# A two-layer graph attention kernel: scores issued two units ahead, and the mix products issued among the score products

### What is the reference?

```python
def _gat_layer(h, adj, W, b):              # twice, with W0, b0 and W1, b1
    att = jnp.matmul(h, h.T) / jnp.sqrt(e)
    A = jnp.where(adj > 0, att, NEG)       # adj here is a fixed block pattern
...
    A = jax.nn.softmax(A, axis=1)
    A = A * 0.5
    A = A.at[d, d].add(0.5)
...
    h_new = jnp.matmul(h, W.T) + b
    return jax.nn.relu(jnp.matmul(A, h_new))

h = jnp.maximum(_layernorm(x), 0.0)
x = x + _L0_gnn_ref(h, adj, ...)           # the two attention layers
h = jnp.maximum(_layernorm(x), 0.0)
x = x + _L1_gnn_ref(h, adj, ...)           # (adj + I), normalised by degrees, @ h @ W.T + b
```

### Which lines change?

The scores of two units are issued before the loop, and in the loop the mix of unit g and the scores of unit g+2 are issued as one sequence: mix product, score product, six times, and then two mix products. The sequence starts behind all waits of both: `exp_ready` for the PSUM buffer of the scores, `prob_ready`, `acc_kept` and `feat_ready` for the mix. The last two units of a layer have a mix alone. The number of products is as before.

```diff
-            def scores(L, g):
-                wait(pe, exp_ready[L], g - 1)
-                if L == 0 and g < UNITS and g % 2 == 0:
-                    pe.wait_ge(low_ready, g // 2 + 1)
-                unit_scores(g // UNITS, g % UNITS).then_inc(scores_ready[L], 3 if L == 1 and g == 2 else 1)
...
+            def mix_step(b, u, buf, i):
+
+                h, t = i // RT, i % RT
+                first, last = u == 0 and h == 0, u == UNITS - 1 and h == 1
+                return nc.tensor.matmul(pAcc[:, t // 2, (t % 2) * W:(t % 2 + 1) * W],
+                                        prob[:, buf, h, t * P:(t + 1) * P], feat[:, 2 * u + h, :],
+                                        start=(first and t % 2 == 0), stop=(last and t % 2 == 1), skip_group_check=True)
+
+            def score_step(b, u, i):
+
+                rows = slice(b * BW, (b + 1) * BW)
+                h, part = i // 3, i % 3
+                cols = slice((2 * u + h) * P, (2 * u + h + 1) * P)
+                return nc.tensor.matmul(pS[:, u % 2, h, :], (high, high, low)[part][:, cols], (high, low, high)[part][:, rows],
+                                        start=(part == 0), stop=(part == 2))
+
+            def wait_for_mix(L, g):
+                b, u = g // UNITS, g % UNITS
+                pe.wait_ge(prob_ready[L], g + 1)
                 if u == 0:
                     wait(pe, acc_kept[L], b)
                 if b == 0 and u % 2 == 0:
                     pe.wait_ge(feat_ready[L], u // 2 + 1)
...
+            def mix(L, b, u, buf):
+                wait_for_mix(L, b * UNITS + u)
+                for i in range(8):
+                    mm = mix_step(b, u, buf, i)
                 mm.then_inc(prob_used[L], 1)
+
+            def wait_for_scores(L, g):
+                wait(pe, exp_ready[L], g - 1)
+                if L == 0 and g < UNITS and g % 2 == 0:
+                    pe.wait_ge(low_ready, g // 2 + 1)
+
+            def scores(L, g):
+                wait_for_scores(L, g)
+                unit_scores(g // UNITS, g % UNITS).then_inc(scores_ready[L], 1)
+
+            def mix_among_scores(L, g):
+
+                b, u = g // UNITS, g % UNITS
+                wait_for_scores(L, g + 2)
+                wait_for_mix(L, g)
+                for i in range(8):
+                    mixed_mm = mix_step(b, u, u % 2, i)
+                    if i < 6:
+                        score_mm = score_step((g + 2) // UNITS, (g + 2) % UNITS, i)
+                    if i == 5:
+                        score_mm.then_inc(scores_ready[L], 3 if L == 1 and g == 0 else 1)
+                mixed_mm.then_inc(prob_used[L], 1)
...
             def attention(L):
                 if L == 0:
                     scores(L, 0)
-                if L == 0:
                     pe.wait_ge(w_low_ready, 2)
                     make_feat(0, 0)
+                    scores(L, 1)
                 for b in range(NB):
                     for u in range(UNITS):
                         g = b * UNITS + u
-                        if g + 1 < NB * UNITS and (L == 0 or g > 0):
-                            scores(L, g + 1)
...
-                        mix(L, b, u, u % 2)
+                        if g + 2 < NB * UNITS:
+                            mix_among_scores(L, g)
+                        else:
+                            mix(L, b, u, u % 2)
```

More of the change, by code:

```diff
@@ L989, in first_scores @@
                 unit_scores(0, g).then_inc(early_scores, 1)
-            def scores(L, g):
-                wait(pe, exp_ready[L], g - 1)
-                if L == 0 and g < UNITS and g % 2 == 0:
-                    pe.wait_ge(low_ready, g // 2 + 1)
-                unit_scores(g // UNITS, g % UNITS).then_inc(scores_ready[L], 3 if L == 1 and g == 2 else 1)
-            def mix(L, b, u, buf):
-                pe.wait_ge(prob_ready[L], b * UNITS + u + 1)
+            def mix_step(b, u, buf, i):
[13 more added lines that the diff above has]
+                pe.wait_ge(prob_ready[L], g + 1)
                 if u == 0:
@@ L1002, in mix @@
                     pe.wait_ge(feat_ready[L], u // 2 + 1)
[L1003 to L1009, removed]
-                mm.then_inc(prob_used[L], 1)
+            def mix(L, b, u, buf):
+                wait_for_mix(L, b * UNITS + u)
+                for i in range(8):
+                    mm = mix_step(b, u, buf, i)
+                mm.then_inc(prob_used[L], 1)
+            def wait_for_scores(L, g):
[16 more added lines that the diff above has]
+                mixed_mm.then_inc(prob_used[L], 1)
             def turn_h1(b):
```

### What did one profiled run look like?

One profiled execution on the slowest core, in us unless ns is written; L12 is line 12 of the kernel. 1 busy time (PEld: TensorE's weight loads), 2 busy tenths in 40 slices (PEclk: granted clock), 3 DMA queues, 4 the chain that ended last, 5 costly groups with the idle time before them and its releaser, 6 DMA issues.

```text
span 1016.9 us, 15667 instructions
## 1 busy us (share of the span) xinstructions
PE 985.9 (97%) x6486; PEld 889.8 (88%) x6486; DVE 507.0 (50%) x850; ACT 505.4 (50%) x698; POOL 87.0 (9%) x75
## 2 busy tenths in 40 slices
PE   3999999999999999988999999999999999989998
PEld 2999999999999999978999999999999999767886
DVE  4555454545444444443345454545454546574444
ACT  4556666666666666521233333333333334556665
POOL 3860000000000000005100000000000000040000
PEclk9999999999999999997999999999999999999999
DMA  9777888888888887640000000000000000110000
GB/s 265 207 160 177 211 222 208 224 212 218 214 212 224 216 215 205 177 137 1 11 2 21 1 22 1 22 1 22 1 21 1 22 1 22 35 64 22 22 11 31
DMA packets 100956, 103.20 MB, mean 101 GB/s; under 512 B 72848, under 2 KB 79760, under 8 KB 100752
## 3 DMA queue, kind: packets, MB, share of 16 engines
q1 hardware_dynamic: 100368, 101.94, 39.0%
q10 hardware_dynamic: 432, 0.20, 0.1%
q0 software_dynamic: 80, 0.02, 0.0%
HBM read 77.48 MB, written 7.86 MB: 84 GB/s over the span
## 4 chain that ended last, share of the span: by engine, by line
PE 95%; DVE 2%; DMA 1%; ACT 1%; issue 0%; DVEq 0%; POOL 0%; POOLq 0%; ACTq 0%
PE pAcc L1006 45%; PE pS L929 12%; PE pS L927 12%; PE pS L928 11%; PE pS L1108 6%; PE pS L1109 6%; DMA adjT<-nat 1%; PE pMisc L1093 1%; DVE adj_wide L879 1%; DVE prob L797 0%; PE pTurn L1018 0%; PE pMisc L929 0%; PE pMisc L928 0%; PE pMisc L927 0%; PE pTurn L938 0%; DMA x_in<-in_x_dram 0%
## 5 line engine op out<-in xcount | busy, mean ns | idle before, releaser
L1006 PEld LDWEIGHTS pAcc<-feat,prob 128*128 128x128 f32 x4096 | 498.0, 193 | 29.8 <-DVE prob L797 10.8
L1006 PE MATMUL pAcc<-feat,prob 128*128 128x129 f32 x4096 | 503.3, 276 | 10.0 <-DVE prob L797 10.0
L797 DVE TENSOR_TENSOR prob<-prob,adjT 128x1024 f32<-128x1024 f32 x256 | 313.5, 1225 | 391.5 <-ACT prob L498 382.5
L498 ACT ACTIVATE prob<-pS 128x1024 f32<-128x1024 f32 x256 | 261.8, 1023 | 417.0 <-PE pS L929 413.5
L927 PE MATMUL pS<-high 128*128 128x512 f32 x512 | 224.2, 438 | 0.0
L929 PE MATMUL pS<-high,low 128*128 128x512 f32 x512 | 204.0, 398 | 0.0
L928 PE MATMUL pS<-low,high 128*128 128x512 f32 x512 | 200.8, 392 | 0.0
L447 ACT ACTIVATE nat<-chunk 128x1024 uint8<-128x1024 f32 x128 | 134.6, 1051 | 11.9 <-DMA adjT<-nat 9.7
L929 PEld LDWEIGHTS pS<-high,low 128*128 128x128 f32 x512 | 96.7, 189 | 22.4
L928 PEld LDWEIGHTS pS<-low,high 128*128 128x128 f32 x512 | 98.1, 192 | 11.9
L1108 PE MATMUL pS<-adj_wide,z_high 128*128 128x512 f32 x256 | 103.3, 403 | 4.7 <-DVE adj_wide L879 2.6
(11 more groups left out here) (107 smaller groups left out, 345.4 us busy)
## 6 DMA issues: line engine op xcount, KB each, us to landing
chunk<-in_adj_dram SPq DMA_DIRECT2D x128, 512.0 KB, 4.2
x_in<-in_x_dram SPq DMA_DIRECT2D x8, 256.0 KB, 5.8
adjT<-nat SPq DMA_TRANSPOSE x128, 3.4
x_block<-in_x_dram SPq DMA_DIRECT2D x8, 256.0 KB, 2.7
x_scratch<-x_block SPq DMA_DIRECT2D x8, 256.0 KB, 2.0
x<-x_scratch SPq DMA_DIRECT2D x1, 2048.0 KB, 7.7
hiT_scratch<-highT SPq DMA_DIRECT2D x7, 256.0 KB, 5.1
loT_scratch<-lowT SPq DMA_DIRECT2D x7, 256.0 KB, 5.3
```

Source lines behind the costliest of these rows:

```text
L498: nc.scalar.activation(prob[:, u % 2, :, :], pS[:, u % 2, :, :], ACT.Exp, scale=SCALE).then_inc(exp_ready[L], 1)
L797: nc.vector.tensor_tensor(pr, pr, adj_unit(b, u), ALU.mult).then_inc(prob_ready[L], 1)
L1006: mm = nc.tensor.matmul(pAcc[:, t // 2, (t % 2) * W:(t % 2 + 1) * W], prob[:, buf, h, t * P:(t + 1) * P], feat[:, 2 * u + h, :], start=(fi ...
```

### How fast was the old version?

| | before |
|---|---|
| median of 3 runs | 1019.03 us (1015.68 to 1019.08) |
| the profiled execution | 1018.68 us, span 1016.9 us |
| TensorE matmul busy | 985.9 us (97%) |
| TensorE weight load busy | 889.8 us (88%) |
| VectorE busy | 507.0 us (50%) |
| ScalarE busy | 505.4 us (50%) |
| one exponential of a unit (L498), mean | 1.023 us |
| one multiplication by the mask (L797), mean | 1.225 us |
| granted TensorE clock, mean | 0.986 |
| chain that ended last | PE 95%; DVE 2%; DMA 1%; ACT 1% |

### What did the forecast say?

The prediction took TensorE, busy in 97% of the span, to bound the kernel where the change acts. It summed 1019 + 10 (every unit) + 12.6 (copy) + 2 (cast) = 1043 us, 80% range 1020 to 1062.

### What happened to the run time?

Change in run time: +1.4%.

The changed kernel takes 1030.44 us (median of 4 runs, 1028.31 to 1033.71) against 1017.67 us before (median of 4); the ratio is 1.0143, 95% interval 1.0118 to 1.0169. By the ratio that is 0.0143 x 1017.67 = 14.5 us slower. The executions also differ in their mean granted clock, and so in time: of those 15, three with 0.986 took 1018.22 to 1020.20 us and four with 0.995 took 1013.77 to 1013.97. Compared at the same mean clock, the changed kernel is 13.9 us slower at 0.986, 13.2 at 0.991 and 14.4 at 0.993 (one execution of it at each, against the median of three, six and one of the kernel before).

The account below looks back on a forecast made before the run.

Parts of the forecast that it names:

- TensorE has almost no wait to hide: Whole kernel: TensorE busy in 97% of the span, mix waits only 10.0 us, so earlier scores gain almost nothing.
- The uncovered copy: At 14 block borders, mix and scores wait for ScalarE's 0.60 us accumulator copy: 0.9 us idle each, 12.6 us.
- The cast of the adjacency behind the copy: At 7 borders of the first layer, a 1.05 us cast delays unit 1's exponential by 0.3 us: 2 us.
- A cost of 0.04 us in every unit: In 254 units, switching between mix and score products six times instead of once costs 0.04 us each: about 10 us.
- the two border terms: At block borders: 12.6 us for the uncovered accumulator copy and 2 us for the first layer's cast delaying the exponential.
- The strongest way to the other side: In 254 units, alternation removes 0.015 us from each of six score products: 23 us less, 1009 us; faster by over 0.5% 0.13.

Follow-up runs that it names:

- those 15: Fifteen executions of the unchanged kernel before, timed beside the follow-up experiments; median 1015.52 us.

### Why was the prediction right, and which of its terms was not?

**The main cause.** The kernel is 14.5 us slower (ratio 1.0143; 13.2 to 14.4 us between executions at the same mean granted clock) because at the 14 borders between blocks TensorE now stands idle for the copy of the accumulator. A unit is 256 neighbours of a block, the mix its product of probabilities and features. In the fused sequence the scores of unit g+2 stand behind all waits of unit g's mix. At a block's first unit one of these is `acc_kept`, the end of ScalarE's 0.60 us copy of `pAcc`. Before, 1.38 us of scores came between the last mix of a block and the first of the next, and covered it; after, nothing does. The trace has 14 such waits, 11.0 us by the idle time that the profile counts from modelled ends, and a block takes 0.96 us more in layer two and 1.03 us more in layer one: 7 x 0.96 + 7 x 1.03 = 13.9 us. With the scores put back unmixed behind the last mix of each block, and everything else left as changed, the kernel took 1016.35 us, 0.9997 of the time before. With no alternation at all but the mix's waits kept ahead of the scores, it took 1029.68 us, 1.0138 of it; with those waits put behind the scores again, 1012.39 us. With the copy made twice it took 1040.31 us, 1.0239 of the time before, and each wait went from 0.78 to 1.41 us.

**TensorE has almost no wait to hide: right.** The prediction said that TensorE, busy in 97% of the span, had 10.0 us of waits of the mix for its probabilities, so that an earlier issue of the scores could gain little. With the scores two units ahead, but each group in a row behind its own waits, the kernel took 0.997 of the time, and what of the gain could be placed was in the first block of layer one, not in the steady units, which took 3.17 us as before.

**The uncovered copy, 0.9 us at 14 borders, 12.6 us: right.** The forecast was that the copy of the accumulator, 0.60 us, and the hand-over at each end would no longer be covered. Measured in the block's length it is 0.96 us in layer two, 13.4 us at 14 borders.

**The cast of the adjacency behind the copy, 0.3 us at 7 borders of layer one, 2 us: too high.** In layer one ScalarE makes a 1.05 us cast behind the copy, which was to delay the exponential of unit 1. The borders of layer one cost 1.03 us and those of layer two 0.96; the 0.07 us between them, 0.5 us at 7 borders, is all that can be put down to it. The late exponential is there, 145.02 where the copy ended at 144.08, but its masked result comes 3 us after the border's restart, when the first mix of unit 1 is just due:

```profile
143.48 0.60 ACT L472 ACTIVATE mixed<-pAcc 128x516 f32<-128x516 f32 x1 [2.09 <-PE pAcc L995]
143.98 1.05 ACT L447 ACTIVATE nat<-chunk 128x1024 uint8<-128x1024 f32 x1
144.23 0.46 PE L995 MATMUL pAcc<-feat,prob 128*128 128x129 f32 x2 [0.78 <-ACT mixed L472]
...
145.02 1.02 ACT L498 ACTIVATE prob<-pS 128x1024 f32<-128x1024 f32 x1
...
146.07 1.23 DVE L797 TENSOR_TENSOR prob<-prob,adjT 128x1024 f32<-128x1024 f32 x1 [3.32 <-ACT prob L498]
```

Restart at 144.23, probabilities ready at 146.07 + 1.23 = 147.30, one step of 3.17 us after the restart at 147.40. The wait of the border pushed the need back as well as the supply.

**A cost of 0.04 us in every unit for passing from mix to score products, 10 us: wrong, and the term that was mis-sized.** The prediction saw the first score product lag by 0.01 us after a mix record and allowed as much for the other direction; five more changes of each in a unit would be 0.05 to 0.10 us, and it took 0.04, without a working, times 254 units. By the starts of the exponentials in layer two, a steady step takes 3.173 us before and 3.170 us after, with six changes from mix to score products in place of one: 0.003 us less, about 0.8 us in the whole kernel. The lag had been read from ends, which the profile models, at the last digit of its rows; over 13 steps it would have had to show as 0.5 us, and 0.04 us less was seen.

The sum was 10 + 12.6 + 2 = 24.6 us. As measured, the two border terms make 13.4 + 0.5 = 13.9 us, and the small gain of the steady units is already in them, as they are taken from whole blocks. That is against the timed 14.5 us (12 to 17 by the interval), and 13.2 to 14.4 us at the same mean clock. So the measured 1030.44 us lies below the forecast 1043, inside its range of 1020 to 1062, and most of the distance is the 10 us for a cost in every unit, which was not there; the two border terms alone would have given 1019 + 14.6 = 1034 us.

**The strongest way to the other side, alternation making score products cheaper by 0.015 us each, 23 us less: did not happen.** A whole unit with six of them became 0.003 us shorter, not 0.09. Were the score products cheaper among mix products, the mix products would have had to take nearly all of it back; the length of a unit shows only the sum.

The Trainium skill, "TensorE: Matmul & The Clock Gate", section "The mechanism", says that matmuls start and end strictly in program order. The trace agrees: with nothing alternated and all waits ahead of the scores, a score product that needs nothing of the copy started only after it, 0.78 us late by the profile's idle time.

### What carries over to other kernels?

When two groups of work on one in-order engine are fused, each inherits the other's waits: list every wait of both, also those that occur once in a block, and ask for each what stood in front of it before. Keep a piece of independent work unfused in front of the rare wait (here the scores issued with the block's last mix, which gave the loss back within the interval). And a cost that is to be paid in every unit is read from a period over many units, not from the ends of two neighbouring records.

### What did the runs show of the hardware?

- Alternating fp32 products of 129 columns with fp32r products of 512 columns and another stationary operand each time costs TensorE nothing in a steady unit of layer two: 3.170 us against 3.173 us when each kind runs in a row.
- The granted clock can differ between executions over the same products. The kernel before took 1018.22 to 1020.20 us in the three executions with a mean clock of 0.986 and 1013.77 to 1013.97 us in the four with 0.995. In the stretch between the layers TensorE idled 2.39 us, and then the clock was 0.50 in the profiled execution of the kernel before; behind 2.40 us of idle in that of the kernel after it stayed at 1.00. The feature products behind it took 0.41 us by their records at the lower clock and 0.28 us at the full one, and the stretch up to the last of them took 8.87 us in the one and 4.76 us in the other. Two spans of single executions that differ by a few us should be compared by stretches at the same clock.
